# Attention scores in four 64x64 array tiles, with the value products a step later

## The diff under test

Each score matmul of 128x128 stationary elements becomes two of 64x64 elements: sequence b of the tile reads partitions b*64 to b*64+63, head group hg writes partitions hg*64 to hg*64+63 of PSUM bank b. The four products of a tile are placed on the four quadrants of the array and issued together, at the end of TensorE's step t for tile t+2. The bank, the maxima and the exponentials are thus split by sequence and no longer by head group, and the rows of a bank hold head groups. q_blk has no zeros and half the elements. The scale of the exponentials is written four times per group of tiles, by partition halves, with four small GpSimd operations for one. The value products of tile t move from the end of step t to the start of step t+1; the copy of their result on ScalarE moves along. On VectorE both maxima now come one after the other, then the division of the attention, then both subtractions. ScalarE and TensorE are reordered accordingly.

```diff
@@ -114,12 +113,13 @@
         mv1 = [sb(f"mv1_{p}", [P, GT, 2]) for p in range(2)]
         rstd1 = [sb(f"rstd1_{p}", [P, GT]) for p in range(2)]
         veps1 = [sb(f"veps1_{p}", [P, GT]) for p in range(2)]
-        exp_scale = sb("exp_scale", [P, TILES])
+        exp_scale = [sb(f"exp_scale{b}", [P, TILES]) for b in range(BPT)]
         neg_half = sb("neg_half", [P, GT])
         eps_sb = sb("eps_sb", [P, GT])
+        ones_sb = sb("ones_sb", [P, S])
         pause = sb("pause", [P, 8])
 
-        q_blk = [sb(f"q_blk{p}", [P, 2, BPT, S]) for p in range(2)]
+        q_blk = [sb(f"q_blk{p}", [P, 2, S]) for p in range(2)]
         k_blk = [sb(f"k_blk{p}", [P, 2, HG, S]) for p in range(2)]
         v_blk = [sb(f"v_blk{p}", [P, BPT, PAIRS, PW]) for p in range(2)]
...
@@ -415,12 +416,13 @@
             nc.gpsimd.memset(neg_half[:, :], -0.5).then_inc(s_half, 1)
             nc.gpsimd.memset(eps_sb[:, :], LN_EPS).then_inc(s_half, 1)
             nc.gpsimd.memset(neg_mean_sb[:, :], -1.0 / D).then_inc(s_half, 1)
+            nc.gpsimd.memset(ones_sb[:, :], 1.0).then_inc(s_half, 1)
             for p in range(2):
                 nc.gpsimd.memset(v_blk[p][:, :, :, :].rearrange("p b j w -> p (b j w)"), 0.0).then_inc(s_vwide, 1)
...
             nc.gpsimd.memset(v_all[:, TILES // 2:, :, :, :, :].rearrange("p t b j e d -> p (t b j e d)"), 0.0)\
                 .then_inc(s_zero[1], 1)
-            pool.wait_ge(s_half, 4)
+            pool.wait_ge(s_half, 5)
 
             def rstd1_of(g):
...
@@ -429,8 +431,14 @@
                 nc.gpsimd.tensor_tensor(rstd1[p][:, :], veps1[p][:, :], neg_half[:, :], ALU.pow).then_inc(s_rstd1, 1)
                 pool.wait_ge(s_rstd1, g + 1)
                 pool.wait_ge(s_any, 2)
-                nc.gpsimd.tensor_tensor(exp_scale[:, tiles], rstd1[p][:, :], any_scale[:, tiles],
-                                        ALU.mult).then_inc(s_escale, 1)
+                for turned in range(2):
+                    for b in range(BPT):
+                        src = slice(b * S, (b + 1) * S)
+                        hg = 1 - b if turned else b
+                        last = nc.gpsimd.tensor_tensor(exp_scale[b][hg * S:(hg + 1) * S, tiles], rstd1[p][src, :],
+                                                       any_scale[src, tiles], ALU.mult)
+                    last.then_inc(s_escale, 1)
+                    pool.wait_ge(s_escale, 2 * g + turned + 1)
 
             def mask_ctx(g):
 
@@ -444,31 +452,31 @@
                 if not first:
                     pool.wait_ge(s_score[1], t - 1)
 
-                nc.gpsimd.tensor_tensor(
-                    q_blk[p][:, :, :, :],
-                    q_all[:, bass.ds(t, 1), :, :].rearrange("p o g (c s) -> p (o g) c s", c=1).broadcast_to([P, 2, BPT, S]),
-                    half_mask_sb.rearrange("p (o b e) -> p o b e", o=1, e=1).broadcast_to([P, 2, BPT, S]), ALU.mult)
-
-            def k_blocks(t, p):
+                q = q_all[:, bass.ds(t, 1), :, :].rearrange("p o g s -> p (o g) s")
+                nc.gpsimd.tensor_tensor(q_blk[p][:, :, :], q,
+                                        ones_sb[:, :].rearrange("p (o s) -> p o s", o=1).broadcast_to([P, 2, S]),
+                                        ALU.mult)
+
+            def k_blocks(t, p, written):
 
                 for g in range(2):
                     last = nc.gpsimd.tensor_tensor(
                         k_blk[p][:, g, :, :],
                         k_all[:, bass.ds(t, 1), g, :].broadcast_to([P, HG, S]),
                         hmask_sb.rearrange("p (h o) -> p h o", o=1).broadcast_to([P, HG, S]), ALU.mult)
-                last.then_inc(s_blk, 1)
+                last.then_inc(written, 1)
 
             mask_ctx(1)
             pool.wait_ge(s_const, 16)
             pool.wait_ge(s_q_sb, 1)
             pool.wait_ge(s_k_sb, 1)
             q_block(0, 0, first=True)
-            k_blocks(0, 0)
+            k_blocks(0, 0, s_blk_first)
             mask_ctx(2)
             rstd1_of(0)
             mask_ctx(3)
             q_block(1, 1, first=True)
-            k_blocks(1, 1)
+            k_blocks(1, 1, s_blk)
 
             LOW_WEIGHTS = ((0, 1, 2), (3, 4), (5, 6), (7, 8))
...
@@ -495,9 +503,11 @@
                     pool.wait_ge(s_nmean2, t - 1)
                     nc.gpsimd.tensor_tensor(bias2[p][:, :], neg_mean2[p][:, :], rstd2[p][:, :], ALU.mult).then_inc(s_bias2, 1)
                 if on(-2):
-                    k_blocks(t + 2, p)
-                    if isinstance(t, int) and t < GROUPS - 1:
+                    k_blocks(t + 2, p, s_blk)
+                    if isinstance(t, int) and t < 2:
                         rstd1_of(t + 1)
+                    if isinstance(t, int) and t == TRAIL:
+                        rstd1_of(GROUPS - 1)
                     if isinstance(t, int) and t == TRAIL:
                         pool.wait_ge(s_q_sb, GROUPS)
                         pool.wait_ge(s_k_sb, GROUPS)
...
@@ -576,16 +586,14 @@
                     act.wait_ge(s_wmoe[0], 16)
                 if isinstance(t, int) and t == TRAIL:
                     act.wait_ge(s_wmoe[1], 16)
-                if on(-1):
-                    if isinstance(t, int) and t < 0:
+                if on(0):
+                    if isinstance(t, int) and t == 0:
                         act.wait_ge(s_vwide, 2)
                         act.wait_ge(s_vden, 2)
-                        act.wait_ge(s_v_sb, 1)
-                    elif isinstance(t, int) and t == 0:
                         act.wait_ge(s_v_sb, GROUPS)
 
-                    nc.scalar.copy(v_blk[q][:, :, :, 0:2 * DV].rearrange("p b j w -> p (b j) w"),
-                                   v_all[:, bass.ds(t + 1, 1), :, :, :, :].rearrange("p o b j e d -> p (o b j) (e d)"))\
+                    nc.scalar.copy(v_blk[p][:, :, :, 0:2 * DV].rearrange("p b j w -> p (b j) w"),
+                                   v_all[:, bass.ds(t, 1), :, :, :, :].rearrange("p o b j e d -> p (o b j) (e d)"))\
                         .then_inc(s_vblk, 1)
                 if on(0):
                     cols = bass.ds(t * W_STEP, W_STEP)
@@ -597,34 +605,36 @@
                                    pt_ps[h][:, :].rearrange("p (j q) -> p j q", q=P)).then_inc(s_pt_sb[h], 1)
 
                 def exponentials(g):
-                    act.wait_ge(s_escale, min((t + 1) // GT + 1, GROUPS) if isinstance(t, int) else GROUPS)
+                    act.wait_ge(s_escale, 2 * (min((t + 1) // GT + 1, GROUPS) if isinstance(t, int) else GROUPS))
                     act.wait_ge(s_sub[g], t + 2)
                     nc.scalar.activation(prob[q][:, g * GN:(g + 1) * GN], prob[q][:, g * GN:(g + 1) * GN], ACT.Exp,
-                                         scale=exp_scale[:, bass.ds(t + 1, 1)]).then_inc(s_exp[g], 1)
-
-                if on(0):
-                    transposed(0)
+                                         scale=exp_scale[g][:, bass.ds(t + 1, 1)]).then_inc(s_exp[g], 1)
+
+                if on(1) and not (isinstance(t, int) and t == TILES):
+                    values_to_sbuf(t - 1)
                 if on(2):
                     act.wait_ge(s_bias2, t - 1)
                     nc.scalar.activation(xn2[p][:, :], x_sb[:, bass.ds(t - 2, 1), :].rearrange("p o d -> p (o d)"),
                                          ACT.Identity, scale=rstd2[p][:, :], bias=bias2[p][:, :]).then_inc(s_xn2, 1)
+                if on(0):
+                    transposed(0)
+                if on(2):
+                    act.wait_ge(s_xt2, t - 1)
+                    cols = bass.ds((t - 2) * P, P)
+                    nc.scalar.copy(xt2[p][:, :], tail_ps[:, 0:P])
+                    nc.scalar.copy(xt2_hi[:, cols], tail_ps[:, 0:P]).then_inc(s_xt2_hi, 1)
                 if on(1):
                     act.wait_ge(s_at, t)
                     nc.scalar.copy(att_t[q][:, :], at_ps[:, 0:P]).then_inc(s_at_sb, 1)
                 if on(0):
                     transposed(1)
-                if on(2):
-                    act.wait_ge(s_xt2, t - 1)
-                    cols = bass.ds((t - 2) * P, P)
-                    nc.scalar.copy(xt2[p][:, :], tail_ps[:, 0:P])
-                    nc.scalar.copy(xt2_hi[:, cols], tail_ps[:, 0:P]).then_inc(s_xt2_hi, 1)
                 if on(-1):
                     exponentials(0)
-                if on(0):
-                    act.wait_ge(s_pvt, t + 1)
-                    nc.scalar.copy(pvt_sb[:, :], pvt_ps).then_inc(s_pvt_sb, 1)
-                if on(-1):
                     exponentials(1)
+
+            def values_to_sbuf(t):
+                act.wait_ge(s_pvt, t + 1)
+                nc.scalar.copy(pvt_sb[:, :], pvt_ps).then_inc(s_pvt_sb, 1)
 
             def weights_to_sbuf(half):
                 act.wait_ge(s_ct, half + 1)
...
@@ -678,6 +688,7 @@
                     weights_to_sbuf(1)
 
             pipeline(act, step)
+            values_to_sbuf(TILES - 1)
             silu(0, 0)
             silu(0, 1)
             peel(step, TILES)
...
@@ -817,11 +828,6 @@
```

(113 more changed lines are left out.)

## The program it belongs to

```python
qh, kh, vh = split_heads(_layernorm(x), Wq), split_heads(ctx, Wk), split_heads(ctx, Wv)
scores = einsum('bhqd,bhkd->bhqk', qh, kh) / scale          # scale = 8 ** -0.5
attn = softmax(where(mask, -1e9, scores), axis=-1)
x = x + einsum('bhqk,bhkd->bhqd', attn, vh).reshape(B, S, D) @ Wo.T

flat = _layernorm(x)
topk_scores, topk_idx = top_k(flat @ router_w.T + router_bias, 2)
combine = zeros((N, 16)).at[arange(N)[:, None], topk_idx].add(softmax(topk_scores))
hidden = silu(einsum('nd,kde->nke', flat, gate_proj)) * einsum('nd,kde->nke', flat, up_proj)
out = einsum('nk,nkd->nd', combine, einsum('nke,ked->nkd', hidden, down_proj))
x = x + out + (silu(flat @ sh_gate.T) * (flat @ sh_up.T)) @ sh_down.T
```

## The kernel as it stood

| what | us |
|---|---|
| median of 3 runs (lowest to highest) | 190.17 (190.17 to 190.92) |
| the profiled execution, its own time | 189.84 |
| span of the profiled execution | 188.0 |
| TensorE busy (matmuls) | 171.2 (91%) |
| VectorE busy | 161.5 (86%) |
| ScalarE busy | 130.3 (69%) |
| GpSimd busy | 89.2 (47%) |
| granted TensorE clock, mean | 0.993 |

### Its profile

How to read it: one execution, slowest core, us unless ns; L and a number is a source line. 1 busy time by engine, 2 the same in 40 slices (tenths; PEclk the granted TensorE clock), 3 DMA queues, 4 the chain that set the end, 5 groups by cost and what they waited for, 6 DMA issues and landing times.

```text
span 188.0 us, 4275 instructions
## 1 busy us (share of the span) xinstructions
PE 171.2 (91%) x1305; PEld 123.7 (66%) x1305; DVE 161.5 (86%) x501; ACT 130.3 (69%) x292; POOL 89.2 (47%) x146
## 2 busy tenths in 40 slices
PE   7787889796999999999999789999999999999962
PEld 7663555454666666666677477788777878788831
DVE  5569999997999999999994899988988899889881
ACT  3195697786899989999989556565555655565541
POOL 7049998369888888888697860400000000000000
PEclk9999999999999999999999999999999999999997
DMA  4999100000000000000003533331545244323301
GB/s 110 300 337 396 67 2 2 3 0 2 3 0 5 0 0 0 0 0 5 0 0 82 160 87 117 119 126 71 156 109 165 72 149 135 130 87 116 111 2 56
DMA packets 12129, 15.43 MB, mean 82 GB/s; under 512 B 1745, under 2 KB 6609, under 8 KB 11985
## 3 DMA queue, kind: packets, MB, share of 16 engines
q1 hardware_dynamic: 10800, 13.79, 22.9%
q10 hardware_dynamic: 1312, 1.46, 2.7%
HBM read 14.06 MB, written 1.18 MB: 81 GB/s over the span
## 4 chain that ended last, share of the span: by engine, by line
PE 58%; DVE 21%; issue 6%; ACT 4%; DMA 4%; POOL 3%; ACTq 1%; DVEq 0%; POOLq 0%
PE bank L1092 33%; PE bank L1039 8%; PE bank L1021 4%; PE bank L1030 4%; DMA mhalf<-mask_half 4%; DVE smax L827 4%; DVE prob L848 3%; DVE hid L904 3%; PE bank L1010 2%; DVE k_all L769 2%; ACT hid_hi L667 2%; PE bank L1000 2%; DVE stats L701 1%; POOL k_blk L455 1%; PE bank L1006 1%
## 5 line engine op out<-in xcount | busy, mean ns | idle before, releaser
L658 ACT ACTIVATE sig<-bank 128x512 f32<-128x512 f32 x36 | 21.5, 600 | 19.8 <-PE bank L1092 19.4
L1039 PE MATMUL bank<-k_blk,q_blk 128*128 128x512 f32 x64 | 33.9, 614 | 1.4 <-POOL k_blk L455 1.2
L455 POOL TENSOR_TENSOR k_blk<-k_all,consts_sb 128x512 f32<-128x512 f32 x32 | 33.2, 1058 | 0.0
L667 ACT CAST hid_hi<-hid 128x512 fp32r<-128x512 f32 (+1 forms) x37 | 22.4, 608 | 11.3 <-DVE hid L904 11.2
L1092 PE MATMUL bank<-xt_hi,w_hi 128*128 (+1 forms) x72 | 29.2, 405 | 0.2 <-ACT sig L658 0.2
L896 DVE TENSOR_TENSOR hid_lo<-hid,hid_hi 128x512 fp32r<-128x512 f32 (+1 forms) x37 | 25.1, 680 | 4.2 <-ACT hid_hi L667 4.1
L1092 PE MATMUL bank<-xt_lo,w_hi 128*128 (+1 forms) x72 | 28.4, 394 | 0.0
L1092 PE MATMUL bank<-xt_hi,w_lo 128*128 (+1 forms) x72 | 28.2, 392 | 0.0
L602 ACT ACTIVATE prob<-prob,exp_scale 128x512 f32<-128x512 f32 x32 | 23.8, 744 | 3.0 <-DVE prob L848 3.0
L887 DVE TENSOR_TENSOR hid_u<-sig,bank 128x512 f32<-128x512 f32 x32 | 21.8, 683 | 3.9 <-PE bank L1092 2.4
L904 DVE TENSOR_TENSOR hid<-hid_u,cb 128x512 f32<-128x512 f32 x32 | 23.0, 719 | 0.0
(11 more groups left out here) (117 smaller groups left out, 330.9 us busy)
## 6 DMA issues: line engine op xcount, KB each, us to landing
cb<-comb_rows SPq DMA_DIRECT2D x64, 128.0 KB, 2.8
w_moe_sb<-w_moe SPq DMA_DIRECT2D x1, 1296.0 KB, 9.5
ctxt_sb<-ctx_t SPq DMA_DIRECT2D x4, 256.0 KB, 8.5
xt_sb<-x_t ACTq DMA_DIRECT2D x4, 256.0 KB, 8.3
x_sb<-x SPq DMA_DIRECT2D x4, 256.0 KB, 10.6
out<-x_sb SPq DMA_DIRECT2D x3, 256.0 KB, 3.1
w_moe_sb<-w_moe SPq DMA_DIRECT2D x1, 432.0 KB, 7.8
w_att_sb<-w_att SPq DMA_DIRECT2D x1, 264.0 KB, 4.4
```

Source lines behind the costliest of these rows:

```text
L455: last = nc.gpsimd.tensor_tensor(k_blk[p][:, g, :, :], k_all[:, bass.ds(t, 1), g, :].broadcast_to([P, HG, S]), hmask_sb.rearrange("p (h o) ...
L658: nc.scalar.activation(sig[r][:, :], gate_ps[r][:, :], ACT.Silu).then_inc(s_sig, 1)
L667: nc.scalar.copy(hid_hi[k][:, cols], hid[k][:, cols]).then_inc(s_hid_hi, 1)
L1039: nc.tensor.matmul(score_ps[g][:, :], q_blk[q][:, g, :, :].rearrange("p b s -> p (b s)"), k_blk[q][:, g, :, :].rearrange("p h s -> p (h s) ...
```

## Expected

The prediction took TensorE to bound the steady attention pipeline. From 190.2 us it took 1.5 for steady steps and 0.5 for late steps, and added 0.6 at the start: 188.8 us, range 186.0 to 191.5.

## Timing with the edit

The edit cost 1.2% of the run time.

The changed kernel takes 192.75 us (median of 8 runs, 191.72 to 194.16) against 190.54 us (189.03 to 191.15) of the kernel before in the same comparison: ratio 1.0118, 95% interval 1.0079 to 1.0158. It is slower by about 1.2%. The profiled execution of it took 193.5 us, with a span of 191.6 us.

A forecast was written before the change was run, and what follows sets the result against it.

The forecast's parts named there:

- four quadrant products cost about as much as one full product, 0.95 us: Score products in TensorE's step: all four run together, in place of two full products taking 1.81 us.
- TensorE's whole step: Steady attention pipeline: TensorE's part of each step falls from 4.52 us to about 3.7 us.
- TensorE bounds: Steady attention pipeline before the change: TensorE busy for all 13.57 us of three steps, VectorE 12.77, ScalarE 12.79.
- the new floor: Steady steps: VectorE and ScalarE each still need 4.26 us a step, which limits the gain.
- the return path: Statistics to bias (1.68 us), then transposes and output projection to the next statistics: about 4.35 us expected a step.
- the late steps: Three late attention steps, with 15.02 us of VectorE work in 15.67 us: may give 0.5 us.
- the start: Kernel start: extra small GpSimd operations cost 1.1 us, halved q_blk returns about 0.5 us; 0.6 us added.
- products that run one after the other: Score products serial: 3.6 us for 1.81, step 6.3 us, about 215 us; no own chance, any slower result 0.19.
- only column halves overlap: Score products overlap partly: TensorE's step stays 4.5 us, kernel 190 to 191 us; no chance of its own given.

## Afterwards

### Why the prediction was wrong

The forecast was a gain of 0.7%, 188.8 us with a range of 186.0 to 191.5 us. Measured were 192.75 us and a loss of 1.2%. A step is here the time from one sum into x on VectorE to the next; as a mean of six steady ones it was 4.58 us before (4.52 in three of the six) and 4.68 us after.

**The main cause is the reordering, not the tile form.** With the orders of TensorE, VectorE and ScalarE put back and the tile form kept, the kernel took 191.29 us, ratio 1.0024 (0.9981 to 1.0067), against 1.0118 (1.0079 to 1.0158) of the whole change. VectorE's new order alone, put into that kernel, made the ratio 1.0208 (1.0164 to 1.0252): the division of the attention stands behind a second maximum, TensorE waits 1.07 us for it in each step instead of 0.47 us, and the step goes from 4.52 to 5.08 us. The later value products and the new order of TensorE and ScalarE, which the whole change has on top of that, give 0.4 us a step back (4.68 us), and lose 1.27 us (8.90 to 10.17 us) in the last two tiles of the attention. These are differences of kernels; each of those orders was not tried alone in the changed kernel, where the chains of waits do not pass through the maxima, and in which part of them the 1.27 us lie is open. Of the 3.6 us between the two profiled spans, 1.82 lie in those last two tiles and 0.62 in the six steady steps.

**The clock is a smaller part.** Six of the eight runs of the changed kernel have mean granted clocks of 0.975 to 0.978, and their mean is 192.95 us. Five runs of the kernel before with such clocks (0.975 to 0.977), taken beside other experiments, have a mean of 191.45 us, and six of the kernel with the orders put back (0.977 to 0.981) 191.42 us. At 0.985 to 0.989 it is 192.1 us (two runs) against 190.2 us (thirteen). At like clocks, then, the change costs 1.5 to 2.0 of its 2.2 us.

**The tile form ran as forecast.** The step "four quadrant products cost about as much as one full product, 0.95 us" was right: in two variants of the kernel they added 1.02 and 1.03 us to the chain, for eight passes, where two full products (four passes) had added 1.81 us; the forecast for one after the other was 3.6 us. The Trainium skill (TensorEngine Tiling (Array Packing), Key Properties) says that tiles of the array load weights and multiply in parallel; the trace agrees with it. It also says there that a change of the tiling mode drains the engine; the trace agrees in that weight loads for the value products begin at 60.98 us, with the end of the score products, after 0.81 us without a load. TensorE's whole step was forecast at 3.7 us, and its busy time in one was 4.05 us with the orders put back and 4.26 us in the changed kernel. Part of this is a piece that had run in the shadow of its neighbour: the attention's transpose adds 0.33 us to the chain with the orders put back, and had added 0.16 us.

**The step that failed first: TensorE's saved time was taken for a shorter step.** The prediction read 13.57 us of busy TensorE in 13.57 us as "TensorE bounds", took the next engine's busy time, 4.26 us a step, as the new floor, and came to 4.35 us. But the second score product stood exactly where TensorE had to wait for the attention's division. The row of waits for the kernel before names it (in total, times, longest), though it costs nothing there, since only the weight load waited while the product still ran:

```profile
PEld bank L995 <- DVE att L838: 3.9, 6, 0.7
```

With the tile form and the order of before, the step was 4.52 us, 0.06 us less than before and not 0.17, and TensorE was busy 12.14 us in 13.56 us. It is set by a loop between two engines: from the score products to VectorE's first maximum and the division (1.26 us), and back through the attention's transpose and TensorE's order to the next score products (3.25 us), 4.51 us a turn. Most of the saving turned into idle time.

**The second: the return path was under-sized, and there were three.** The prediction named the path from the statistics through the norm and the output projection and gave it, without a sum, 4.35 us a step. Two loops of 4.72 and 4.69 us stood side by side in the changed kernel: through GpSimd's key blocks, whose wait was put ahead of the output projection; and the one it had named, through the norm, its transpose, the copies on ScalarE and the router. Moving the wait alone behind the output projection left the step at 4.61 us; that and the old order around the attention's transpose together left it at 4.70 to 4.73 us, with a third loop of 4.71 us as the whole chain, through scores, value products, transposes, rows and attention. The first of these, an engine that waits for a semaphore earlier in its order than it needs it, could be read from the diff.

**The third: the late steps and the handover.** The forecast was 0.5 us less in three late steps; they took 14.44 us against 14.38 us. In the kernel before the chain runs on VectorE alone from 87.0 to 94.8 us, so a shorter TensorE could give nothing there. The last two intervals, where the expert products start, were not in the sum at all, and they are the largest difference between the two traces, 10.17 us against 8.35 us. There VectorE has no maxima left to fill its time, and the attention of a tile is one bare chain, in which the value products (0.58 us), a group of transposes (0.59 us) and up products (0.70 us) now stand between the gate products and the attention's rows. Putting only the value products of tile 14 back to the end of their step did not change it (4.84 and 5.36 us against 4.80 and 5.37 us), because the rows still stood behind the transposes and the up products. With the orders put back it was 8.34 us.

**The fourth, the start, had the wrong sign in these traces.** Forecast were 0.6 us more for GpSimd. The four small scale products took 0.98 us, yet the fourth sum into x came at 49.73 us, against 50.22 us before. The fifth came at 55.49 us against 54.77 us, but behind an interval of 5.76 us in which the clock fell; two variants without a fall there have it at 54.45 and 54.49 us. With GpSimd's power and scale products moved, the fourth sum came at 49.75 us and the kernel took 192.69 us, ratio 1.0124 (1.004 to 1.0207), so they cost nothing that was seen.

**The rivals.** The forecast's way to a slower kernel, products that run one after the other, did not happen, and neither did its milder form, in which only column halves overlap. The kernel was slower for another reason, which the prediction did not name among its rivals.

### What to carry to other kernels

An engine that is busy for the whole of a step need not be all that sets the step: ask of each of its pieces whether it stands in a wait, and what the engine would wait for if that piece were gone. When a change reorders several engines at once, write down every loop that comes back to its own start across the steps, with its sum; here three of them lay within 0.03 us of each other, and opening one gave 0.07 us a step, opening two nothing. Look for the end of the pipeline too: an order that costs nothing in the steady part can cost the most where the next stage begins and the usual fillers are gone.

### What the hardware showed

The granted clock fell to half of full speed for 3 to 4 us in places that differ from trace to trace. In the changed kernel it followed a stretch in which TensorE was busy for 0.30 of 2.00 us (stretch, its length, busy time of TensorE, its weight loads, VectorE, ScalarE and GpSimd, then the granted clock):

```profile
46.00:48.00 2.00, 0.30 (x3) 0.27 (x3) 1.82 (x5) 0.89 (x2) 1.84 (x5) 1.00 0.00 0
50.00:52.00 2.00, 2.00 (x32) 0.58 (x28) 1.33 (x14) 1.22 (x4) 1.20 (x4) 0.50 0.00 0
```

While it was low, the same step took 5.76 us instead of 4.7 us. The kernel with the orders put back had such an interval too (6.35 us), and a second fall at 110 to 114 us. In three others it came at 38 to 42 us, and in one not before the expert products, and in these four the clock stayed at 1.00 from 49 to 53 us; in two of them TensorE had been busy for 1.08 and 0.96 of the 2.00 us from 46 to 48 us. Why it falls at one place in one trace and at another in the next is not shown.
